# The softmax reciprocal of a transformer block writes the widened tile itself

### Which function is being tuned?

```python
# self-attention, 16 heads of 16 channels
scores = einsum('bnqhd,bnkhd->bnhqk', q, k) / sqrt(D)
attn = softmax(scores)
o = einsum('bnhqk,bnkhd->bnqhd', attn, v)
...
# cross-attention: the 16 largest scores of each row alone
top_s, top_i = top_k(scores, 16)
attn = softmax(top_s)
o = einsum('bhqk,bhqkd->bqhd', attn, vg)
```

### What was edited?

VectorE's reciprocal reads the 16 sums of each query with a repeated read, each 16 times, and writes the 256 columns of `p_inv_wide` itself. The tile `p_inv` and the GpSimd copy with its semaphore go away, and PE waits for the reciprocal where it waited for the copy. Since `p_inv_wide` has one buffer, the wait for the transposes of the sequence before moves from GpSimd to VectorE.

```diff
--- before.py
+++ after.py
@@ -291,7 +272,6 @@
         prob = sb("prob", [P, 2, 8, P])
         probT = sb("probT", [P, 2, 8, P])
         p_sum = sb("p_sum", [P, 2, H])
-        p_inv = sb("p_inv", [P, 2, H])
         p_inv_wide = sb("p_inv_wide", [P, H, D])
 
         stats_b = top2[:, :, 0:6]
@@ -338,7 +318,7 @@
         names = ("arrived filled4 filled5 filled6 filled7 drained4 drained5 drained6 drained7 "
                  "vec_1_loaded vec_a_loaded vec_b_loaded rb_ready "
                  "var_ready rstd_ready xn_ready var_ready_b rstd_ready_b xn_ready_b "
-                 "scored maxed exped picked turned copied inverted widened valued inv_copied o_ready dve_step act_step "
+                 "scored maxed exped picked turned copied inverted valued inv_copied o_ready dve_step act_step "
                  "th_ready hidden_ready wmax_ready wgt_ready lexp_ready "
                  "gate_ready summed x_loaded loaded moved mix_free").split()
         R = {n: sem(n) for n in names}
@@ -528,13 +508,6 @@
                 for stage, (name, k) in steps:
                     if name == "ln":
                         rstd_a(k if steps is ONLY_A else k - 1)
-                    elif (name == "unit_a" and k % 2 == 0 and k % UNITS) or name == "last_a":
-                        m = (k - 1) // 2 if name == "unit_a" else k // 2
-                        pool.wait_ge(R["inverted"], m + 1)
-                        if m:
-                            pool.wait_ge(R["valued"], m)
-                        pool.tensor_copy(p_inv_wide[:, :, :], p_inv[:, m % 2, :].unsqueeze(2).to_broadcast([P, H, D]))\
-                            .then_inc(R["widened"], 1)
                     elif name == "lnb":
                         pool.wait_ge(R["var_ready_b"], k - 2)
                         pool.tensor_tensor(rstd_b[:, :], var_eps_b[:, :], minus_half[:, :], ALU.pow)\
@@ -714,7 +687,7 @@
                             mm(bank[5][32 * g:32 * g + 32, c * P:(c + 1) * P],
                                vM[:, b, 4 * c + g, e:e + 2, :].rearrange("p i d -> p (i d)"),
                                probT[:, j // 8, j % 8, :], start=e == 0, stop=e == 1)
-                pe.wait_ge(R["widened"], n + 1)
+                pe.wait_ge(R["inverted"], n + 1)
                 for c in range(KC):
                     last = nc.tensor.transpose(
                         bank[5][:, (KC + c) * P:(KC + c + 1) * P],
@@ -1260,7 +1233,10 @@
                     dve.wait_ge(R["exped"], 4 * n + 4)
                 else:
                     dve.wait_ge(R["picked"], 4 * (n - G) + 4)
-                v.reciprocal(p_inv[:, n % 2, :], p_sum[:, n % 2, :]).then_inc(R["inverted"], 1)
+                if n:
+                    dve.wait_ge(R["valued"], n)
+                v.reciprocal(p_inv_wide[:, :, :], p_sum[:, n % 2, :].unsqueeze(2).to_broadcast([P, H, D]))\
+                    .then_inc(R["inverted"], 1)
 
             def output(n):
```

### What did one profiled run look like?

The page is one execution under the profiler, slowest core; times in us unless marked ns, Lnnn a source line. Parts: engine busy times, 40 slices in busy tenths (PEclk is TensorE's granted clock), DMA queues, the critical chain, the costliest instruction groups (busy, mean ns, idle before and its releaser), DMA issues.

```text
span 3906.8 us, 54937 instructions
## 1 busy us (share of the span) xinstructions
PE 3499.9 (90%) x17336; PEld 2012.6 (52%) x17336; DVE 2542.4 (65%) x11732; ACT 1714.6 (44%) x5062; POOL 171.0 (4%) x287
## 2 busy tenths in 40 slices
PE   6689899898999989899898989989899998989978
PEld 5454555545554454555445555454555445455545
DVE  2666849577594866749476584856749486584942
ACT  4454363534535354363534436354353534436321
POOL 0000000000000000000000000000000000000000
PEclk7889999999999999999999999999999999999989
DMA  6000000000000000000000000000000000000000
GB/s 193 22 3 22 8 6 20 5 22 8 22 6 3 22 8 22 8 17 9 5 22 8 22 7 8 18 7 22 8 22 5 4 22 8 22 8 6 19 5 6
DMA packets 63502, 66.74 MB, mean 17 GB/s; under 512 B 22329, under 2 KB 55772, under 8 KB 62684
## 3 DMA queue, kind: packets, MB, share of 16 engines
q1 hardware_dynamic: 63196, 62.82, 4.9%
HBM read 36.39 MB, written 9.63 MB: 12 GB/s over the span
## 4 chain that ended last, share of the span: by engine, by line
PE 38%; DVE 32%; issue 21%; ACT 6%; POOL 1%; SPq 1%; DVEq 0%; POOLq 0%; another core or an unknown queue 0%; ACTq 0%
PE bank L830 9%; PE bank L729 7%; PE bank L840 6%; DVE left L1233 5%; DVE left L1243 5%; DVE prob L1253 4%; DVE top L1230 4%; DVE top L1240 3%; PE score L681 3%; PE score L693 2%; DVE z L1394 2%; PE bank L714 2%; ACT prob L1026 2%; DVE hidden L1334 2%; PE bank L753 2%
## 5 line engine op out<-in xcount | busy, mean ns | idle before, releaser
L1026 ACT ACTIVATE prob<-score,neg_max 128x128 f32<-128x128 f32 x2048 | 656.0, 377 | 649.4 <-DVE neg_max L1236 581.5
L830 PE MATMUL bank<-hB,w_m 128*128 128x512 f32 x1024 | 475.8, 604 | 15.8 <-ACT hB L1010 9.8
L902 PE MATMUL bank<-hB,w_e 128*128 128x512 f32 x768 | 381.9, 621 | 34.3 <-DVE z L1394 33.7
L917 PE MATMUL bank<-w_e,hidden 128*128 128x256 f32 x1536 | 365.7, 383 | 47.5 <-DVE xnb L1416 27.7
L902 PE MATMUL bank<-xnb,w_e 128*128 128x512 f32 x768 | 365.2, 598 | 0.0
L1129 ACT ACTIVATE th<-z 128x512 f32<-128x512 f32 x224 | 141.2, 630 | 481.3 <-DVE z L1394 481.3
L681 PE MATMUL score<-kM,qT 32*128 32x256 f32 x2048 | 300.4, 405 | 34.9 <-ACT probT L1040 29.7
L693 PE MATMUL score<-ident,prob 128*128 128x128 f32 x2048 | 273.0, 277 | 62.4 <-DVE prob L1253 60.2
L917 PEld LDWEIGHTS bank<-w_e,hidden 128*128 128x128 f32 x1536 | 276.7, 190 | 100.1 <-DVE xnb L1416 34.9
L693 PEld LDWEIGHTS score<-ident,prob 128*128 128x128 f32 x2048 | 240.5, 143 | 165.7 <-issue 83.7
L1040 ACT ACTIVATE probT<-score 128x1024 f32<-128x1024 f32 x256 | 263.4, 1029 | 107.7 <-PE score L693 107.7
(11 more groups left out here) (195 smaller groups left out, 5040.8 us busy)
## 6 DMA issues: line engine op xcount, KB each, us to landing
x_in<-in_x SPq DMA_DIRECT2D x17, 512.0 KB, 3.5
ctx_a<-in_ctx SPq DMA_DIRECT2D x17, 512.0 KB, 3.4
ctx_b<-ctx_a SPq DMA_DIRECT2D x16, 512.0 KB, 2.9
ctxT_b<-ctxT_a SPq DMA_DIRECT2D x16, 512.0 KB, 3.7
out<-xnb SPq DMA_DIRECT2D x64, 128.0 KB, 1.7
w_ada<-in_L_xcond_w_ada SPq DMA_DIRECT2D x1, 2304.0 KB, 8.6
w_m<-in_L_xcond_w_m SPq DMA_DIRECT2D x1, 2048.0 KB, 13.9
e<-in_L_xcond_e_w SPq DMA_DIRECT2D x3, 512.0 KB, 6.9
```

The source lines that it names most:

```text
L830: last = mm(ps[:, :], w_m1[:, kk, c0:c0 + P], hB[:, kk, :], start=kk == 0, stop=kk == KC - 1)
L902: last = mm(bank[b][:, :], w[:, k0 + kk, c0:c0 + P], source[:, kk, :], start=k0 + kk == 0, stop=k0 + kk == 2 * KC - 1)
L917: mm(o, hidden[:, j, k * P:(k + 1) * P], w, start=j == chunks[0], stop=False)
L1026: last = f_(prob[:, k % 2, j, :], score[:, k % 2, j, :], ACT.Exp, scale=float(D) ** -0.5, bias=neg_max[:, k % 2, j:j + 1], **kw)
```

### How fast was the old version?

| | |
|---|---|
| Time, median of 3 runs | 3917.87 us (3916.27 to 3918.03) |
| Span of the profiled execution (its own time) | 3906.8 us |
| PE busy | 3499.9 us (90%) |
| VectorE (DVE) busy | 2542.4 us (65%), 11732 instructions |
| ScalarE (ACT) busy | 1714.6 us (44%) |
| GpSimd (POOL) busy | 171.0 us (4%), 287 instructions |
| Mean granted TensorE clock | 0.971 |
| Share of the chain that ended last | PE 38%, DVE 32%, issue 21%, ACT 6%, POOL 1% |
| Reciprocal of line 1263 | 128 times, 246 ns each |
| GpSimd copy of line 536 | 128 times, 398 ns each |

### Did it help?

The kernel now needs 2.0% more time.

The changed kernel takes 3997.84 us (median of 4 runs, 3990.8 to 4002.3) where the kernel before takes 3917.71 us (4 runs, 3916.27 to 3918.03): slower by 80.1 us, ratio 1.0203, 95% interval 1.0189 to 1.0218.

What follows compares the result with a forecast made beforehand. The prediction took VectorE's queue to bound cross-attention and PE to fill self-attention. Its terms 66 + 3 + 10 us, less a few, made about 75 us, so 3992 us, range 3955 to 4035.

Steps and rivals of the forecast that it cites:

- main cause: VectorE's reciprocal: cost grows with its length, about 1.37 us more for each of 128, paid where VectorE is on the path.
- The size of the reciprocal: VectorE's reciprocal of 256 elements: about 1.6 us, from 246 ns for 16 plus 5.7 ns per further element.
- The three reciprocals inside cross-attention, 66 us: Mid-queue on VectorE, busy 19.12 of 20 us: 3 x 1.37 = 4.1 us per group, 16 groups, 66 us.
- a part may be taken back where VectorE waits anyway: Cross-attention: VectorE's existing waits may absorb part of the 66 us, less a few us in the sum.
- The fourth reciprocal, at the end of the stage, 3 us: End of cross-attention: reaches past PE's value matmuls by only about 0.2 us; 3 us in the sum.
- Self-attention, 10 us: VectorE busy 11.21 of 20 us, so most growth falls into idle time; 10 us over all rounds, first included.
- The moved wait and the GpSimd copy: VectorE's wait on earlier values costs nothing, the output step needs them already; the removed 0.40 us copy was hidden at stage end.
- The strongest way to the other side: Wide reciprocal takes about 0.42 us, VectorE grows 0.17 us each, kernel unchanged at about 3917 us; within 0.2% given 5%.

### Why was the prediction right, and where its terms were off?

Forecast was 3992 us, in a range from 3955 to 4035 us, with slower at 92%; measured is 3997.84 us, 80.1 us over the kernel before. The direction, the range and the main cause held, but several terms of the sum did not have the size that was given to them, and one was missing. That the total came out within 6 us is in part luck.

- **Main cause.** VectorE's reciprocal of 256 elements takes 1748 ns where that of 16 took 246 ns. Three of the four per round in cross-attention stand in the queue of the engine that everything there waits for, and delay all behind them by 1.49 us each: 71.6 us over 16 groups, out of 93.7 us by which the two traced executions differ (80.1 us by the medians). With the width alone changed, and the GpSimd copy and PE's wait for it kept, the kernel took 4000.65 us. With all else of the change and a 16 wide reciprocal followed by a copy on VectorE, it took 3932.66 us.
- **The size of the reciprocal.** It was put at about 1.6 us, from the 178 ns of 4 elements and the 246 ns of 16, at 5.7 ns per element. It measured 1748 ns, and 949 ns at 128 elements, which is 6.3 ns per element from 16 on (703/112 and 799/128). So the estimate was low by 0.13 us each, 6 us over 48 of them.
- **The three reciprocals inside cross-attention, 66 us.** 3 x 1.37 x 16 became 71.6 us. The remark that a part may be taken back where VectorE waits anyway did not hold for them: in the main loop each step grew by 1.48 to 1.50 us in every round.
- **The fourth reciprocal, at the end of the stage, 3 us.** It was to reach past PE's value matmuls by about 0.2 us; the transposes started 0.40 us later in 15 rounds, 6.1 us in all. The handoff to PE after the reciprocal, which used to be hidden as well, now shows. With this one reciprocal widened and the seven others of a group left alone, the kernel took 3910.78 us against 3915.15 us, no clear difference: the 6.1 us were made good by a wait of VectorE in the experts that was 5.4 us shorter, in that kernel and in the fully changed one alike.
- **Self-attention, 10 us.** In the main loop nothing is paid there: the distance between its reciprocals is unchanged to 0.01 us, and the first round adds 2 us. The idle time of VectorE hides them as forecast, and the 10 us were too much for that stage.
- **Missing term: the turn of the rounds.** It was in no term of the sum. The q and k projections there, with the idle time before them, took 210.6 us instead of 200.1 us, and TensorE's clock was at its lower level for 97.2 us of the turns instead of 70.9. These 10.5 us took, by chance, the place of the 10 us given to self-attention. How much this term can be shows where the change was made in self-attention alone: 3950.38 us, 35.2 us over the kernel before by the medians. Between the traces it is 43.9 us, of which 30.6 us are in those projections and none between the reciprocals of the stage that was changed, the first round apart.
- **The moved wait and the GpSimd copy.** Both were called free, and they are. VectorE's idle time before the reciprocals is 79.4 us in both kernels. The copy of 0.40 us stood beside PE's value matmuls, and taking it away saved nothing there.
- **The strongest way to the other side** was a wide reciprocal as quick as another operation on 256 elements. VectorE's copy of 256 elements with the same repeated read took 0.29 us, so the read was quick, but the reciprocal was not.

The Trainium skill describes the operation on the page "VectorE: DVE Perf Modes", section "First, the fixed hardware budget": the reciprocal is an iterative divide with a repeat count of 8. The trace agrees in that it is far from the rate of a copy, with 1748 ns against 294 ns for the same 256 elements; the count itself is shown by no run here.

What is left open: the parts do not add up to the whole. The change in self-attention alone costs 35.2 us and in cross-attention alone 99.8 us, yet both together cost 80.1 us. The projections at the turn of the rounds differ in the same way: 30.6 us more in the first, 25.4 in the second, 10.5 with both. About half of that excess, 15.4 us in the first and 13.1 us in the second, is a pause of PE between the second and the third of 16 matmuls, with nothing in the profile that it waits for; neither the kernel before nor the fully changed one has it. What makes this pause, and what decides how long the lower clock lasts at a turn, was not tried.

### What carries over to other kernels?

Widen after the reciprocal, not before it: the reciprocal is paid by element written, also when its input is one number repeated, and a copy with a repeated read is several times quicker. An instruction taken from an idle engine (here GpSimd, busy 4% of the span) saves nothing if its wait was hidden, while its replacement is paid in full if it lands in the queue of the engine that bounds the stage. Read the slope of an operation from two sizes in the profile; here the two smallest, 4 and 16 elements, gave 5.7 ns per element where the larger ones gave 6.3. When the parts of a change do not add up, look for idle time that is in neither end: 28.5 us here.

### What did the runs show of the hardware?

- **VectorE's reciprocal.** 128 partitions x 4, 16, 128 and 256 float32: 178, 246, 949 and 1748 ns. From 16 on it is 6.3 ns per element and partition.
- **TensorE's clock at the turn of a round.** After the turn, in which PE is idle (57.3 us ahead of these matmuls in all), the granted clock is 0.5 of full, 1.2 GHz instead of 2.4, while the first projections run. Two windows of the kernel with the wide reciprocals in self-attention alone, where the third column from the end is the clock:

```profile
963.00:968.00 5.00, 3.44 (x5) 1.35 (x5) 1.66 (x7) 0.69 (x1) 1.02 (x1) 0.50 0.01 3
968.00:973.00 5.00, 5.00 (x13) 2.27 (x12) 0.00 (x0) 2.13 (x4) 0.00 (x0) 0.89 0.00 0
```

These matmuls start 0.85 us apart at the lower level and 0.43 us apart at the full one; PE also stands idle for 1.6 us of the first window. The same 256 matmuls took 142.8 us in the kernel before and 157.6 us with the wide reciprocals in self-attention alone, though no instruction that does work was changed between the last reciprocal of the round before and them. In the 16 us at one turn the mean was 0.79 before and 0.68 there, and 0.79 also in the kernel with the change at the last sequence alone, where the group took 142.3 us:

```profile
L734 PE MATMUL bank<-hT,w_qkv 128*128 128x512 f32 x256 | 142.3, 718 | 58.4 <-issue 57.3 <-SPq L483 1.1
```

- **A pause of PE.** In the two kernels with the change in one of the two attentions alone, PE has one wait more for four sequences of a round. There it stands idle for 0.6 to 1.8 us between the second and the third projection of a round, and the profile shows nothing that it waits for. In the others it does not, but for 0.4 us at most.

On the clock, the page "TensorE: Matmul & The Clock Gate" of the Trainium skill, section "What's actually happening", calls the window of the gate "free-running" and says that it does not reset when a kernel starts. If so, a kernel whose rounds have another length meets the gate at another point of the window. The runs agree in that the shift over a turn varies between rounds of the same code, from -0.5 to 2.1 us in the changed kernel; they do not show the window itself.
